# Window sums in both column halves of the array, 264 tiles picked by matmul, and an earlier register load on VectorE

**Profile.** How to read it: one execution, slowest core, us unless ns; L and a number is a source line. 1 busy time by engine, 2 the same in 40 slices (tenths; PEclk the granted TensorE clock), 3 DMA queues, 4 the chain that set the end, 5 groups by cost and what they waited for, 6 DMA issues and landing times.

```text
span 1639.7 us, 53864 instructions
## 1 busy us (share of the span) xinstructions
PE 1596.5 (97%) x18182; PEld 1542.8 (94%) x18182; DVE 1332.8 (81%) x1391; ACT 347.5 (21%) x661; POOL 1223.9 (75%) x1303
## 2 busy tenths in 40 slices
PE   5899999999999999999999999999999999999996
PEld 5899999999999999999999999999999999999995
DVE  6788887888887888888888788888788878878874
ACT  4431111212112112211211111211221211212111
POOL 6777777777777777777777777777777777777774
PEclk9999999999999999999999999999999999999998
DMA  8333332323333333333333333323333332323222
GB/s 176 71 72 72 70 79 65 80 64 79 66 79 65 76 75 71 73 66 79 69 74 72 71 73 72 74 69 73 71 72 78 67 78 65 80 65 78 66 59 47
DMA packets 177806, 120.89 MB, mean 74 GB/s; under 512 B 107140, under 2 KB 156018, under 8 KB 177528
## 3 DMA queue, kind: packets, MB, share of 16 engines
q0 software_dynamic: 40992, 42.04, 13.9%
q1 hardware_dynamic: 105754, 56.86, 13.4%
q10 hardware_dynamic: 30782, 18.51, 4.8%
HBM read 114.08 MB, written 3.20 MB: 72 GB/s over the span
## 4 chain that ended last, share of the span: by engine, by line
POOL 74%; issue 24%; PE 1%; DMA 0%; DVE 0%; POOLq 0%; ACT 0%; DVEq 0%
POOL gathered L427 74%; PE p_pick L1076 0%; DMA src_first<-in_src_dram 0%; PE p_edges_T L1076 0%; PE p_bc L1076 0%; DMA gathered<-Y_rows,src_last 0%; POOL Y L457 0%; PE p_pick L1069 0%; DVE Y L881 0%; POOLq L453 0%; PE p_edges_T L1069 0%; PE p_bc L1069 0%; PE p_bc L1032 0%; PE p_messages L1025 0%; DVE total L866 0%
## 5 line engine op out<-in xcount | busy, mean ns | idle before, releaser
L427 POOL DMA_INDIRECT gathered<-Y_rows,src_all x1238 | 1168.2, 944 | 377.6 <-issue 377.6
L1018 PE MATMUL p_pick<-Y_parts,onehot_src 128*128 128x192 bf16 x12397 | 1053.8, 246 | 7.8 <-DVE onehot_src L812 7.4
L1018 PEld LDWEIGHTS p_pick<-Y_parts,onehot_src 128*128 128x128 bf16 x12397 | 1027.6, 98 | 12.6 <-issue 10.5
L812 DVE TENSOR_TENSOR onehot_src<-p_dve,block_start 128x6272 bf16<-128x6272 int16 x253 | 860.5, 3422 | 6.5
L1025 PE MATMUL p_messages<-onehot,messages 128*64 128x72 f32 x3126 | 238.4, 230 | 4.9 <-ACT messages L568 4.9
L796 DVE TENSOR_TENSOR p_messages<-p_messages,gathered 128x512 f32<-128x512 f32 x191 | 133.3, 698 | 132.3 <-DMA gathered<-Y_rows,src_all 111.5
L1025 PEld LDWEIGHTS p_messages<-onehot,messages 128*64 128x64 f32 x3126 | 209.3, 137 | 29.1 <-ACT messages L568 5.9
L1001 PE MATMUL p_messages<-w_edges,edges_T 128*128 128x128 f32 x1564 | 213.3, 280 | 3.7 <-ACT edges_T L548 3.7
L1001 PEld LDWEIGHTS p_messages<-w_edges,edges_T 128*128 128x128 f32 x1564 | 190.9, 192 | 5.1 <-ACT edges_T L548 3.3
L548 ACT COPY edges_T<-p_edges_T 128x512 f32<-128x512 f32 x196 | 114.5, 584 | 379.8 <-PE p_edges_T L983 370.8
L562 ACT ACTIVATE match<-src_spread,minus_node 128x128 int16<-128x128 int32 x190 | 82.9, 436 | 526.8 <-issue 526.8
(11 more groups left out here) (119 smaller groups left out, 199.3 us busy)
## 6 DMA issues: line engine op xcount, KB each, us to landing
row_tile<-Y_rows SPq DMA_DIRECT2D x2560, 0.2 KB
edges<-in_edge_attr_dram SPq DMA_DIRECT2D x190, 192.0 KB
gathered<-Y_rows,src_all POOLq DMA_INDIRECT x1238
slow_tile<-Y_rows ACTq DMA_DIRECT2D x1152, 0.2 KB
edges<-in_edge_attr_dram SPq DMA_DIRECT2D x191, 64.0 KB
src_spread<-in_src_dram ACTq DMA_DIRECT2D x127, 64.0 KB
src_spread<-in_src_dram ACTq DMA_DIRECT2D x63, 128.0 KB
Y_rows<-Y SPq DMA_DIRECT2D x6, 256.0 KB
```

Of the source, the lines that this page charges most:

```text
L427: nc.gpsimd.indirect_dma_start(out=gathered[c % G][0:parts, j * D:(j + 1) * D], out_offset=None, in_=table, in_offset=bass.IndirectOffsetO ...
L812: nc.vector.tensor_tensor(onehot_src[k % SLOTS][:, :, :], sources.unsqueeze(1).to_broadcast([P, NW, P]), block_start[:, :, :], ALU.is_equa ...
L1018: last = nc.tensor.matmul(p_pick[k % 2][:, 0:3 * D], onehot_src[k % SLOTS][:, b, :], Y_parts[:, b, :], start=(b == 0), stop=(b == NW - 1))
```

**Timings so far.**

| | us |
|---|---|
| median of 3 runs (1639.28 to 1639.89) | 1639.65 |
| the profiled execution, its own time | 1641.58 |
| the profiled execution, first to last instruction (span) | 1639.7 |

**Task.**

```
Y      = relu(concat(x[src], edge_attr) @ M_W.T + M_b)      one message per edge
Z      = segment_sum(Y, dst, 6250)                          summed at the edge's end
H_next = relu(concat(x, Z) @ U_W.T + U_b)
out    = layernorm(x + H_next)
```

**Modification.** There are three edits.

1. **Window sums.** The windows' sums are kept apart for even and odd tiles: `p_windows[u][0]` is in partitions 0 to 63 (the array's lower 64 columns), `p_windows[u][1]` in 64 to 127 (the upper ones), at the same 72 columns of the same PSUM bank. The matmuls still stand in the order of the tiles, so they alternate between the halves. DVE then adds two windows to `XZ` where it added one: the even one where the only one was, the odd one behind `add_rows`. It waits for a semaphore of its own between them.
2. **Picks.** Tile 6 of the chunks c with c % 18 == 8 (8, 26, ..., 188: eleven chunks) is picked as well; 264 picks instead of 253, and 1227 gathers of `Y_rows` for full chunks instead of 1238.
3. **Register load.** DVE loads the window's first node at the end of the step before, behind the one-hots of `src`, not between the one-hot of `dst` and the addition.

```diff
     def picked_tiles(c):
-        return [TILES - 2, TILES - 1] if c % 3 == 0 else [TILES - 1]
+        return [TILES - 2, TILES - 1] if c % 9 in (0, 3, 6) or c % 18 == 8 else [TILES - 1]
...
-        p_windows = [p_messages[u][D:P, 0:WIN] for u in range(SLOTS)]
+        p_windows = [[p_messages[u][h0 * D:(h0 + 1) * D, 0:WIN] for h0 in range(2)] for u in range(SLOTS)]
...
-            def add_window(c):
+            def add_even(c, columns):
+                nc.vector.tensor_tensor(columns, columns, p_windows[c % SLOTS][0], ALU.add).then_inc(s_even_added, 1)
+
+            def add_odd(c, columns):
+                return nc.vector.tensor_tensor(columns, columns, p_windows[c % SLOTS][1], ALU.add)
+
+            def window_columns(c):
                 start = dve.value_load(base_i[0:1, c:c + 1], min_val=0, max_val=N - 1)
+                return XZ[D:P, bass.ds(start, WIN)]
+
+            def start_window(c, columns):
+                if c > 0:
+                    dve.wait_ge(s_chunk_added, c)
                 dve.wait_ge(s_window, c + 1)
-                columns = XZ[D:P, bass.ds(start, WIN)]
-                nc.vector.tensor_tensor(columns, columns, p_windows[c % SLOTS], ALU.add).then_inc(s_chunk_added, 1)
+                add_even(c, columns)
+
+            def end_window(c, columns):
+                dve.wait_ge(s_even_added, c + 1)
+                add_odd(c, columns).then_inc(s_chunk_added, 1)
...
                         if c > 0:
-                            add_window(c - 1)
+                            start_window(c - 1, columns)
...
                     add_rows(c)
+                    if narrow and c > 0:
+                        end_window(c - 1, columns)
...
                     for k in picks_of[c + 2]:
                         compare_src(c + 2, k)
+                    if narrow:
+                        columns = window_columns(c)
                 if narrow:
-                    add_window(NC)
+                    start_window(NC, columns)
+                    end_window(NC, columns)
...
                 for j in range(tiles):
-                    last = nc.tensor.matmul(p_windows[u], messages[u][:, j * D:(j + 1) * D],
-                                            onehot[u][:, j, :], start=(j == 0), stop=(j == tiles - 1))
+                    last = nc.tensor.matmul(p_windows[u][j % 2], messages[u][:, j * D:(j + 1) * D],
+                                            onehot[u][:, j, :], start=(j < 2), stop=(j >= tiles - 2))
```

More of the change, by code:

```diff
@@ L288, in gnn_residual_layernorm_kernel @@
         s_window_added = sem("s_window_added")
+        s_even_added = sem("s_even_added")
         s_src_spread = [sem(f"s_src_spread{u}") for u in range(SLOTS)]
@@ L826, in add_all_windows @@
                     columns = XZ[D:P, bass.ds(w * WIN, WIN)]
-                    nc.vector.tensor_tensor(columns, columns, p_windows[c % SLOTS],
-                                            ALU.add).then_inc(s_window_added, 1)
+                    add_even(c, columns)
+                    dve.wait_ge(s_even_added, c * NWIN + w + 1)
+                    add_odd(c, columns).then_inc(s_window_added, 1)
                 dve.wait_ge(s_window_added, (c + 1) * NWIN)
```

**Effect.** New time over old: 0.9932, so faster.

| | median us | lowest to highest | runs |
|---|---|---|---|
| before | 1639.77 | 1639.28 to 1640.08 | 4 |
| changed | 1629.29 | 1627.32 to 1630.72 | 4 |

The ratio is 0.9932, 95% interval 0.9920 to 0.9944: faster by about 0.7%. The medians are 10.5 us apart, where 13.7 were forecast. The changed kernel's runs scatter over 3.4 us, those of before over 0.8. The profiled execution of the changed kernel took 1629.82 us, its span is 1628.0.

The account below looks back on a forecast made before the run. POOL's gathers were taken as the bound: eleven fewer give -13.73 us, every other term zero, so 1625.9 us on the median of 1639.65. Its own range was 1624 to 1630 by the tail's bounds, widened to 1624 to 1647.

Parts of the forecast that it names:

- Gathers: On POOL: eleven fewer at 1.2486 us each, 13.73 us off, all on the path while POOL sets the pace.
- Picks: On PE: eleven more at 4.05 us each, 44.6 us in all, gaining only if window sums give back 0.22 us per chunk.
- the second rival: On PE: matmuls enter one at a time whatever columns they use, window stays 1.15 us, about 1670 us; chance 0.11.
- Window sums: On PE: eight tiles take 9 steps of 0.063 us instead of 16, saving 0.44 us per chunk.
- The rule on issue: For PE's matmuls, from the Trainium skill: about 62 ns each to issue, starts come no closer, so nothing would be saved.
- The first rival: On PE: the halves load weights one at a time, 55 ns each, saving 0.13 us per chunk; 1645 us, chance 0.10.
- Additions on DVE: Window additions: one more of 234 ns per chunk, delaying the next picks' one-hots by 0.23 us, costed at nothing.
- Register load: On DVE's sequencer: 304 ns, covered both where it stood and at its new place; zero both ways.
- DVE as the bound: A rival: DVE's work grows to 129 us per pattern, leaving 15.9 for waits; some 85 us more (1724), chance 0.03.
- Tail: End of the program: the last addition is doubled, 0.3 us more stays hidden behind PE's filling matmuls; taken as 0.
- falls some 6 us behind and makes it up later: Chunks 6 to 9, two double chunks in a row: PE needs 37.2 us, POOL 31.2; POOL does not wait.
- What would show it: Signs named beforehand: right if the chain stays at POOL for 98%; wrong if gathers wait for DVE or PE has no gaps.

Follow-up runs that it names:

- the halves alone: The changed kernel with the 253 picks of before, so 1238 gathers again: 1639.21 us against 1639.52, ratio 0.9999.
- the kernel before with five buffers: The kernel of before with five buffers for the edges' rows instead of three, nothing else: 1640.42 us, ratio 1.0002.
- The version with five buffers: The changed kernel with five buffers for the edges' rows instead of three, so SP may load up to five chunks ahead: 1625.81 us, ratio 0.9920.

**Why the prediction was right, and where its size was off.**

- **Gathers.** 1227 at 1.2487 us, the last one 13.5 us sooner against 13.73 forecast. Right.
- **Picks.** 4.04 us each on PE (between starts, where nothing waits); alone they cost 30.3 us, inside the 28 to 32 of the second rival. Right.
- **Window sums.** 0.65 us against 0.71 forecast. The prediction had counted nine steps, with the two matmuls of one tile in one half and the next tile's first beside the second of them. There are eight pairs that start together, so 0.50 us is saved, not 0.44. The rule on issue that was weighed against it does not bind here: starts come 7 ns apart. The speed-up of the Trainium skill ("TensorE: Matmul & The Clock Gate", "Measured speedup vs the span model") for column tiles agrees in kind: 16 steps became 8.
- **Weight loads.** The first rival falls: loads to different halves start 7 ns apart and last 137 ns, so they run side by side, and the time with a load at work almost halves, 209.3 to 112.4 us. The Trainium skill says so too ("TensorEngine Tiling (Array Packing)", "Key Properties").
- **Additions on DVE.** The odd one costs nothing, as the halves alone show. **Register load**: nothing, as forecast. **DVE as the bound**: 88% busy, not the bound; its sums of picks do hold PE up for 15.5 us, which matters only where PE has no room.
- **Tail.** Not quite hidden. The doubled last addition ended at 1601.04 and PE went on 0.15 us later, the same 0.15 us as where a pick waited for a one-hot: PE was waiting for it. From the last filling matmul to the update are 0.19 us, against 0.08 with one addition (the kernel before with five buffers), so some 0.1 us of the 0.3 is on the path.
- **The step that failed** is "all of it on the path as long as POOL sets the pace" together with "falls some 6 us behind and makes it up later". POOL was 13.5 us faster, but the program did not end with POOL. I had priced PE's pattern at 140.85 us against POOL's 144.84 and looked for nothing else that PE needs in that time. SP feeds it, with three buffers and 16 single row fetches in most steps, and PE's short chunks of 6.2 us overtake SP's steps of 8.8. Five waits of 12.4 us in all came of it, the addition of rows came 12.7 us after its chunk's last gather in chunk 171, where the text had put PE some 6 behind, and still 5.4 at the tail where it had been 1.5, and the term of 13.7 measured 10.5 at the median. With five buffers the same change measures 13.7. Of SP's small margin there was a sign before the change: in these steps its queue waited for PE only 17 times, 59.8 us in all, and 16 times, 54.6 us, after it.
- **Luck.** 1629.29 still lies in the text's own range of 1624 to 1630, but those bounds were set for the clock at the tail. The 3 us came from SP, which the range had not considered.
- **What would show it.** The signs of an error that the text named did not come: POOL's waits for DVE's addition of rows are eleven of 0.3 us, which delayed nothing, and PE has gaps. The chain, which was to stay at POOL for 98%, at 64% did show that something was off.

**What to carry to other kernels.**

When two engines are level, moving work from the one to the other pays only if the receiving engine gets room in the same change, and the room has to be priced against every queue that feeds it: here a third queue, SP's, was nearly level as well and hidden by the second. A queue that keeps up on the mean can still stop an engine whose steps are uneven, so look at the short steps and at how many buffers lie between, not only at the sum over a pattern. And where the balance is that fine, the right number of items to move is found by trying: 253, 264, 269 and 274 picks gave 1640, 1626, 1621 and 1646 us, the first without, the others with the halves and five buffers.

**What the runs showed of the hardware that was not expected.**

Two fp32 matmuls of 64 columns each, in the two halves of the array, start 7 ns apart, and each half keeps the full step of 0.063 us, with the weight loads side by side too.

The granted clock fell to 0.50 (1.2 GHz) four times in the middle of the changed kernel, each time at a wait of PE of 2 to 4 us or just behind it; in the middle of the kernel before it was 1.00. Two of the four are at the longest waits for edges (0.50 from 1246.00 to 1249.20 and from 1348.30 to 1351.60), so late edges cost PE more than the wait. Another such place, the clock of the stretch in the third last column and the picks behind the wait in the timeline:

```profile
640.00:660.00 20.00, 17.56 (x197) 16.71 (x195) 15.53 (x17) 2.96 (x6) 15.12 (x17) 0.91 0.34 75
...
647.64 9.90 PE L1042 MATMUL p_pick<-Y_parts,onehot_src 128*128 128x192 bf16 x98 [2.20 <-DVE onehot_src L814]
```

The wait of 2.20 us is followed by 98 pick matmuls in 9.90 us instead of 8.25, so it cost PE some 1.65 us on top. The version with five buffers had five such falls in its middle and still reached the forecast gain of 13.7 us.
